# A layer of linear attention and feed-forward: another order of TensorE's blocks, the carried state as one identity product, epsilon on GpSimd

### Which function is being tuned?

```python
h = layernorm(x)                                     # eps 1e-5
q, k, v = h @ W_q.T, h @ W_k.T, h @ W_v.T            # 16 heads of 16
phi_q, phi_k = elu(q) + 1, elu(k) + 1
attn = tril(phi_q @ phi_k.T)                         # within a chunk
y = (attn @ v + phi_q @ S_prefix) / clip(attn.sum(-1) + phi_q @ z_prefix, 1e-6)
x = x + y @ W_o.T                                    # S, z: sums over all earlier chunks
h = layernorm(x)
h_prev = h shifted by one token
xr, xk = h_prev + mu_r * (h - h_prev), h_prev + mu_k * (h - h_prev)
x = x + sigmoid(xr @ W_r) * (relu(xk @ W_k) ** 2 @ W_v)
```

### What was edited?

TensorE does both attentions of a group behind the queries, then feed-forward keys, keys, values and gate without a break, then both turns; the output projection goes between the scores and the state products of the first tile, and the turning of x2 between those of the second. The second tile's attention has space of its own in `bank_kv`. The carried state is copied by ScalarE to `carry`, unmasked, and added by one product with the full identity instead of four with 32 of its columns each. GpSimd adds epsilon to the variance, which VectorE did. The orders of VectorE and ScalarE follow: shift and mixes of group i-2 are now at the start of pass i. The diff, cut to its core:

```diff
@@ banks
-        ps_y = [b[:, 0:HEADS * VW].rearrange("p (g w) -> p g w", w=VW)
-                for b in [bank_y] * (TILES * MACROS - 1) + [bank_kv]]
+        KVW = KB * CHUNKS * VW
+        ps_y = [bank_y[:, 0:HEADS * VW].rearrange("p (g w) -> p g w", w=VW),
+                bank_kv[:, KVW:KVW + HEADS * VW].rearrange("p (g w) -> p g w", w=VW)]
@@ gpsimd
-            def rstd(m, ve, out, done, signal):
-                pool.wait_ge(done, m + 1)
+            def rstd(m, mv, ve, out, done, summed, signal):
+                pool.wait_ge(done, TILES * (m + 1))
+                g.tensor_scalar(ve[:, :], mv[:, :, 1], LN_EPS, None, ALU.add).then_inc(summed, 1)
+                pool.wait_ge(summed, m + 1)
                 g.tensor_tensor(out[:, :], ve[:, :], minus_half[:, :], ALU.pow).then_inc(signal, 1)
@@ scalar
+            def keep_carry(m, t):
+                n = TILES * m + t
+                if carried(n):
+                    act.wait_ge(state_ready, n + 1)
+                    a.activation(carry[:, :, 0], ps_kv.rearrange("p b (c w) -> p b c w", c=CHUNKS)[:, :, CHUNKS - 1],
+                                 ACT.Copy).then_inc(carry_ready, 1)
...
             for i in range(MACROS):
+                if i >= 1:
+                    keep_carry(i - 1, 1)
                 raw(i, ps_q, q_relu, q_exp, pe_q, phi_q_ready, q_raw_ready)
+                if 2 <= i <= LAST:
+                    round_xk(i - 2)
                 if i >= 2:
+                    round_xr(i - 2)
                     relu_keys(i - 2)
                     square(i - 2)
-                    round_xr(i - 2)
-                    round_act(i - 2)
                 raw(i, ps_k, k_relu, k_exp, pe_k, phi_k_ready, k_raw_ready)
+                if i >= 2:
+                    round_act(i - 2)
+                values_for_state(i, (0, 1))
                 if i >= 1:
                     round_y(i - 1)
-                values_for_state(i)
+                values_for_state(i, (2, 3))
...
                 values_for_pairs(i, (2,))
+                keep_carry(i, 0)
                 if i >= 1:
                     keep_x2T(i - 1)
                 values_for_pairs(i, (3,))
-                if 1 <= i <= SPLIT:
-                    round_xk(i - 1)
@@ vector
-                dve.wait_ge(mv_sem, 2 * (m + 1))
-                v.tensor_scalar(ve[:, :], mv[:, :, 1], LN_EPS, None, ALU.add).then_inc(ve_sem, 1)
...
+                if i >= 2:
+                    time_shift(i - 2)
+                    mix(i - 2, mu_k_sb, xk, xk_hi_ready, xk_ready)
+                    mix(i - 2, mu_r_sb, xr, xr_hi_ready, xr_ready)
                 if i >= 1:
                     normalise(i - 1, 0)
                 if i >= 2:
-                    mix(i - 2, mu_r_sb, xr, xr_hi_ready, xr_ready)
+                    rest_xk(i - 2)
...
+                if i >= 3:
+                    residual(i - 3)
                 if i >= 1:
                     rest_y(i - 1)
                 if i + 1 < MACROS:
                     normal1(i + 1)
+                mask_scores(i, 0)
                 if i >= 2:
                     rest_act(i - 2)
-                if i >= 3:
-                    residual(i - 3)
                 if i >= 1:
                     residual1(i - 1)
                     statistics2(i - 1)
-                mask_scores(i, 0)
+                keep_state(i, 0)
                 if i >= 1:
                     normal2(i - 1)
-                keep_state(i, 0)
...
@@ tensor: state_products
+                if n >= 1 and carried(n - 1):
+                    pe.wait_ge(carry_ready, carries(n - 1))
...
-                    for g in range(SLOTS):
-                        last = mm(ps_kv[32 * g:32 * g + 32].rearrange("p b (c w) -> p b c w", c=CHUNKS),
-                                  ident[:, 32 * g:32 * g + 32],
-                                  before[:, :, g * VW:(g + 1) * VW].unsqueeze(2).to_broadcast([P, KB, CHUNKS, VW]),
-                                  start=False, stop=True, skip_group_check=True)
+                    last = mm(ps_kv.rearrange("p b (c w) -> p b c w", c=CHUNKS), ident[:, :],
+                              carry[:, :, :, :].to_broadcast([P, KB, CHUNKS, VW]),
+                              start=False, stop=True, skip_group_check=True)
@@ tensor: attend
-                elif m < LAST:
-                    pe.wait_ge(yn_ready, n)
                 else:
                     pe.wait_ge(state_ready, n + 1)
+                    if carried(n):
+                        pe.wait_ge(carry_ready, carries(n))
@@ tensor: the loop
                 queries(i)
                 if i >= 1:
                     attend(i - 1, 0)
+                    attend(i - 1, 1)
                 if i >= 2:
                     ffn_keys(i - 2)
-                if i >= 1:
-                    attend(i - 1, 1)
                 keys(i)
                 values(i)
-                if i >= 1:
-                    turn_y(i - 1)
                 if i >= 2:
                     ffn_gate(i - 2)
+                if i >= 1:
+                    turn_y(i - 1)
                 turn_keys(i)
-                if i >= 1:
-                    project_out(i - 1)
                 scores(i, 0)
+                if i >= 1:
+                    project_out(i - 1)
                 state_products(i, 0)
                 if i + 1 < MACROS:
                     turn_x(i + 1)
                 if i >= 2:
                     ffn_values(i - 2)
+                scores(i, 1)
                 if i >= 1:
                     turn_x2(i - 1)
-                scores(i, 1)
                 state_products(i, 1)
```

More of the change, by code:

```diff
@@ L111, in build @@
         state = sb("state", [P, STATES, KB, CHUNKS, SLOTS * VW])
+        carry = sb("carry", [P, KB, 1, VW])
         den = sb("den", [P, TILES, HEADS])
@@ L221, in build @@
         k_par_ready = sem("k_par_ready")
+        carry_ready = sem("carry_ready")
         q_raw_ready = sem("q_raw_ready")
@@ L276, in build, with carried, carries @@
         SPLIT = LAST - 1
+        def carried(n):
+            return (n + 1) % SEQ_TILES != 0
+        def carries(n):
+            return n + 1 - (n + 1) // SEQ_TILES
         def live(m):
@@ L356, in _ @@
             pool.wait_ge(const_ready, CONSTS)
-            rstd(0, ve1, rstd1, ve1_ready, rstd1_ready)
+            rstd(0, mv1, ve1, rstd1, mv1_ready, ve1_ready, rstd1_ready)
             for i in range(MACROS):
@@ L360, in _ @@
                 if i + 1 < MACROS:
-                    rstd(i + 1, ve1, rstd1, ve1_ready, rstd1_ready)
+                    rstd(i + 1, mv1, ve1, rstd1, mv1_ready, ve1_ready, rstd1_ready)
                 if i >= 1:
-                    rstd(i - 1, ve2, rstd2, ve2_ready, rstd2_ready)
+                    rstd(i - 1, mv2, ve2, rstd2, mv2_ready, ve2_ready, rstd2_ready)
                 if i == 0:
@@ L367, in _ @@
             for t in range(TILES):
+                pool.wait_ge(mv2_ready, TILES * LAST + 1 + t)
+                g.tensor_scalar(ve2[:, t:t + 1], mv2[:, t, 1:2], LN_EPS, None, ALU.add).then_inc(ve2_ready, 1)
                 pool.wait_ge(ve2_ready, LAST + 1 + t)
@@ L424, in keys_by_token, with values_for_state @@
                         ACT.Copy).then_inc(k_par_ready, 1)
-            def values_for_state(m):
+            def values_for_state(m, chunks):
                 act.wait_ge(pe_v, m + 1)
@@ L433, in values_for_state @@
                 heads = ps_v.rearrange("p t (h d) -> p t h d", d=DH)
-                for c in range(CHUNKS):
+                for c in chunks:
                     rows = slice(0, (c + 1) * CHUNK)
@@ L646, in statistics, with moments @@
                     v.bn_stats(stats[:, t], src[:, t]).then_inc(signal, 1)
-            def moments(m, stats, mv, ve, stats_sem, mv_sem, ve_sem):
+            def moments(m, stats, mv, stats_sem, mv_sem):
                 dve.wait_ge(stats_sem, 2 * (m + 1))
@@ L660, in statistics1 @@
                 statistics(x_sb[:, m % 4], stats1, stats1_ready)
-                moments(m, stats1, mv1, ve1, stats1_ready, mv1_ready, ve1_ready)
+                moments(m, stats1, mv1, stats1_ready, mv1_ready)
             def normal1(m):
@@ L715, in normalise @@
                 dve.wait_ge(pe_y, n + 1)
-                v.tensor_scalar(den[:, t], ps_y[n][:, :, DH], DEN_MIN, None, ALU.max).then_inc(den_ready, 1)
+                v.tensor_scalar(den[:, t], ps_y[t][:, :, DH], DEN_MIN, None, ALU.max).then_inc(den_ready, 1)
                 dve.wait_ge(den_ready, n + 1)
@@ L721, in normalise @@
                     dve.wait_ge(pe_yT, m)
-                v.tensor_tensor(yn[:, t], ps_y[n][:, :, 0:DH],
+                v.tensor_tensor(yn[:, t], ps_y[t][:, :, 0:DH],
                                 rden[:, t].unsqueeze(2).to_broadcast([P, HEADS, DH]),
@@ L744, in statistics2 @@
                 statistics(x2[:, m % 2], stats2, stats2_ready)
-                moments(m, stats2, mv2, ve2, stats2_ready, mv2_ready, ve2_ready)
+                moments(m, stats2, mv2, stats2_ready, mv2_ready)
             def normal2(m):
```

(34 more changed lines are left out.)

### What did one profiled run look like?

One profiled execution on the slowest core, in us unless ns is written; L12 is line 12 of the kernel. 1 busy time (PEld: TensorE's weight loads), 2 busy tenths in 40 slices (PEclk: granted clock), 3 DMA queues, 4 the chain that ended last, 5 costly groups with the idle time before them and its releaser, 6 DMA issues.

```text
span 174.8 us, 7583 instructions; the slowest of 8 cores (171.8 to 174.8 us)
## 1 busy us (share of the span) xinstructions
PE 162.5 (93%) x3260; PEld 145.4 (83%) x3260; DVE 140.8 (81%) x381; ACT 123.4 (71%) x301; POOL 32.3 (19%) x38
## 2 busy tenths in 40 slices
PE   5689987898999999999999999999999999999892
PEld 5579876787899889988998899878998999767691
DVE  5557577798986998899889988898799976889863
ACT  8627999697469957897589866974699479724350
POOL 5104122301060105110421023100601040100200
PEclk9978999999999999999999999999999999999999
DMA  4791000001000000030003000300010001001011
GB/s 132 195 273 60 4 6 4 2 13 55 4 0 4 4 4 6 0 124 4 4 2 124 4 4 0 118 11 0 4 56 11 6 0 41 28 4 57 3 56 67
DMA packets 6849, 6.52 MB, mean 37 GB/s; under 512 B 928, under 2 KB 6816, under 8 KB 6816
## 3 DMA queue, kind: packets, MB, share of 16 engines
q1 hardware_dynamic: 6816, 6.03, 11.7%
HBM read 3.93 MB, written 2.10 MB: 35 GB/s over the span
## 4 chain that ended last, share of the span: by engine, by line
PE 73%; issue 9%; DVE 8%; DMA 5%; POOL 3%; SPq 1%; POOLq 0%; ACT 0%
PE bank L995 20%; PE bank L1004 12%; PE bank_scores L1109 6%; PE bank_y L1145 6%; PE bank_y L1133 5%; DMA w_nat<-in_L_attn_W_v_dram 5%; PE bank_kv L1081 4%; PE bank_y L1004 4%; PE bank L1174 3%; POOL rstd L336 2%; PE bank L1034 2%; PE bank L1064 1%; PE bank_kv L1087 1%; PE bank L1155 1%; DVE stats L646 1%
## 5 line engine op out<-in xcount | busy, mean ns | idle before, releaser
L443 ACT ACTIVATE v_pair<-bank 32x128 f32<-32x128 f32 x128 | 35.0, 274 | 2.9
L343 POOL TENSOR_TENSOR q_par<-phi_q,par_mask 128x1024 f32<-128x1024 f32 x8 | 15.1, 1894 | 66.6 <-DVE phi_q L683 66.6
L336 POOL TENSOR_TENSOR rstd<-ve,minus_half 128x2 f32<-128x2 f32 x15 | 12.6, 843 | 48.4 <-DVE ve L655 48.3
L436 ACT ACTIVATE v_state<-bank 32x512 f32<-32x512 f32 (+3 forms) x32 | 16.1, 576 | 0.1
L995 PE MATMUL bank<-xT_hi,w_hi 128*128 128x256 f32 x64 | 14.8, 314 | 0.6 <-DVE xT_lo L675 0.6
L1109 PE MATMUL bank_scores<-q_par,phi_k 32*32 32x64 f32 x1024 | 13.9, 222 | 0.1
L1109 PEld LDWEIGHTS bank_scores<-q_par,phi_k 32*32 32x32 f32 x1024 | 11.2, 103 | 2.8 <-issue 1.8
L995 PE MATMUL bank<-xT_lo,w_hi 128*128 128x256 f32 x64 | 13.4, 293 | 0.0
L693 DVE TENSOR_TENSOR probs<-bank_scores,causal 128x512 f32<-128x512 f32 x16 | 11.0, 689 | 3.0 <-PE bank_scores L1109 3.0
L995 PE MATMUL bank<-xT_hi,w_lo 128*128 128x256 f32 x64 | 13.3, 291 | 0.0
L995 PEld LDWEIGHTS bank<-xT_hi,w_hi 128*128 128x128 f32 x64 | 10.2, 198 | 2.7 <-issue 1.3
(11 more groups left out here) (195 smaller groups left out, 442.8 us busy)
## 6 DMA issues: line engine op xcount, KB each, us to landing
x_sb<-in_L_attn_x_dram SPq DMA_DIRECT2D x8, 256.0 KB, 4.7
out_dram<-out_sb SPq DMA_DIRECT2D x7, 256.0 KB, 2.2
w_nat<-in_L_attn_W_q_dram SPq DMA_DIRECT2D x1, 256.0 KB, 3.5
w_nat<-in_L_attn_W_k_dram SPq DMA_DIRECT2D x1, 256.0 KB, 7.0
w_nat<-in_L_attn_W_v_dram SPq DMA_DIRECT2D x1, 256.0 KB, 7.9
w_nat<-in_L_attn_W_o_dram SPq DMA_DIRECT2D x1, 256.0 KB, 8.5
w_nat<-in_L_ffn_W_r_dram SPq DMA_DIRECT2D x1, 256.0 KB, 8.7
w_nat<-in_L_ffn_W_k_dram SPq DMA_DIRECT2D x1, 256.0 KB, 8.9
```

The costliest lines, as they stand in the source:

```text
L336: g.tensor_tensor(out[:, :], ve[:, :], minus_half[:, :], ALU.pow).then_inc(signal, 1)
L343: g.tensor_tensor(q_par[:, m % 2].rearrange("p b g r q -> p (b g) r q"), phi_q[:, :, :].rearrange("p b (g q) -> p (b g) q", q=CHUNK).unsqu ...
L436: a.activation(v_state[rows, m % 2, :, c, :, 0:DH], heads[rows], ACT.Copy).then_inc(v_ready, 1)
L443: a.activation(v_pair[key_rows(slot, c), m % 2, c].rearrange("p t b r s w -> p (t b) r s w")[:, :, :, slot, 0:DH], pairs[c * CHUNK:(c + 1) ...
```

### How fast was the old version?

| | before |
|---|---|
| median of 3 runs | 176.02 us (175.7 to 188.91) |
| the profiled execution's time | 176.85 us |
| its span, slowest core | 174.8 us (cores 171.8 to 174.8) |
| TensorE busy | 162.5 us, 93%, 3260 matmuls |
| VectorE busy | 140.8 us, 81% |
| ScalarE busy | 123.4 us, 71% |
| GpSimd busy | 32.3 us, 19% |

### What did the forecast say?

It took TensorE's nearly unbroken stream and its waits as the bound: 0.3 us a group net, 2 us over seven groups, half a microsecond at the end, some gained by the freed bank; 176.0 + 1 to 2, predicted 177.2 us (173.0 to 181.5).

### Faster or slower?

Change in run time: +5.3%.

| | before | changed |
|---|---|---|
| time, ratio with its 95% interval | 1 | 1.0526 [1.042, 1.0632] |
| median | 176.15 us | 190.35 us |
| undisturbed timings | 175.7, 176.0 and 176.3 us | 184.54 and 185.99 us |
| span of the profiled core | 174.8 us | 184.3 us |
| TensorE, VectorE busy | 162.5, 140.8 us | 166.3, 142.7 us |

The kernel became 5.3% slower. Two of the four timings behind the changed kernel's median had one die at a lower clock; the ratio leaves them out, so 185.3 us, the mean of the other two, is the time to compare with.

The account below looks back on a forecast made before the run.

Parts of the forecast that it names:

- Joining the keys and the gate saves 0.16 and 0.1 us: On TensorE, joining feed-forward keys to the keys and gate to the values saves about 0.16 and 0.1 us.
- What gave it back: On TensorE, scores parted from state products, by output projection or turning of x2, give 0.1 to 0.2 us back.
- The full identity product costs nothing: Carried state on TensorE: two records of 136 columns take 0.23 us, as four column groups did; no change.
- The keys wait 0.4 us for their rest: Feed-forward keys could start at 4.1 us, but their rest ends about 4.5 us in: 0.4 us of wait.
- Epsilon on GpSimd brings 0.4 us more to the turning of x2: A GpSimd operation ahead of the 0.69 us power adds 0.4 us on the way to the turning of x2.
- 0.3 us a group net, over seven groups: Whole loop: losses partly overlap, leaving 0.3 us net a group, 2 us over seven groups.
- the half microsecond at the end: At the kernel's end, half a microsecond of loss besides the seven groups' 2 us.
- Some is gained by the freed bank: The freed bank gains some time, no size given, set against the losses in the sum.
- The strongest way to end slower, 0.7 us a group and 181 us: New waits add up, VectorE being nearly full: 0.7 us a group, 181 us; slower by over 2% had chance 0.23.

### Why was the prediction wrong?

It said 177.2 us, at most 181.5, and no change beyond 2%. The kernel became slower by 5.3%, about 9 us.

**The main cause.** The new order makes TensorE wait on VectorE's in-order list at places that the old order kept clear of it. With the order alone (carried state by four products and epsilon on VectorE as before) the kernel was 2.75% slower, 4.8 us, and a steady pass took 19.28 us for 18.44. In a steady pass of the full change TensorE stood idle 0.59 us ahead of the four joined blocks, for the rest of the feed-forward keys' input, and 0.19 us ahead of the output projection, for the rest of y, while VectorE itself stood idle 1.58 us because y is turned only behind the joined blocks. The new order also put VectorE's rest of the gate's input beside GpSimd's product of 1.89 us, where it took 1.77 us and not 0.69. That stop cost nothing as long as the other waits stood: in the changed kernel with the statistics moved ahead of it the operation took 0.83 us, and a pass stayed at 19.50 us. On the chain VectorE's share of the span rose from 8% to 31%, and TensorE's fell from 73% to 40%.

The joined blocks by themselves are not the cause. From the order alone, with three places mended, the kernel ran at 173.74 us, 1.3% faster than the one before, with the feed-forward keys still joined to keys and values and both attentions together. The mends were: the keys' rest ahead of the first normalisation, with the gate's mixes behind it (a pass from 19.28 to 19.14 us); the second half of the pass as before, on all engines (19.17 us, but the last pass from 20.29 to 18.66); the statistics ahead of the gate's rest (18.24 us). The ratios went 1.0275, 1.0218, 1.019 and 0.987; only the last step is clear of their intervals. The second mend takes back a part of TensorE's new order, so what is shown for VectorE's list is the first and the third. Whether the new second half could be had without loss is open: no run kept it together with the third mend and the carried state as before.

**The second cause, a third of the loss.** In the very first pass the state products waited 2.23 us for ScalarE's first copy of the carried state, which stood behind its value copies, and the next block of twelve ran at a granted clock of 0.52, near the 1.2 GHz level, so that it took 2.8 us and not 1.8. With this first copy alone moved up in ScalarE's list the wait was 0.40 us, the clock 1.00 and the kernel at 182.1 us, 3.2 us faster than the changed one. Two cores had the long wait and kept the full clock; against them the low clock cost 1.3 us, so the wait itself cost about 1.8.

Point by point:

- *Joining the keys and the gate saves 0.16 and 0.1 us.* Right. From start to start the four blocks took 1.62, 1.52, 1.44 and 1.52 us before, and 1.52, 1.42, 1.44 and 1.48 after: 0.24 us less. What gave it back was under-sized at 0.1 to 0.2 us: with the waits taken off, the two scores blocks took 1.74 us for 1.57, and the turns of y and of the keys, now side by side, 0.97 us for 0.72. TensorE's own work in a pass did not shrink.
- *The full identity product costs nothing.* Wrong in two ways. The state products with it took 0.95 us from their start to the next work, against 0.84, so 0.1 us twice a pass; undoing it, with its copies, took 0.10 us off a pass. And the product needed a copy by another engine, for which the sum had no term. The first copy's place in ScalarE's list, the 3.2 us above, was the largest term missing from it.
- *The keys wait 0.4 us for their rest.* The mechanism was right, the size 0.59 us. But the prediction took this wait for a cost by itself. With VectorE's operation out of the way the wait moved: 0.39 us when only the gate's mixes went behind, and with the rest ahead of the normalisation none, but then 0.20 us ahead of the gate. The step that failed was to take TensorE's stream for the bound and to add up waits one at a time, while VectorE's list closes a loop around the pass.
- *Epsilon on GpSimd brings 0.4 us more to the turning of x2.* Over-sized. VectorE's wait for the power grew from 0.20 to 0.52 us, but with epsilon back on VectorE a pass fell by only 0.13 us, about 0.8 us in all.
- *0.3 us a group net, over seven groups.* A steady pass grew by 1.06 us and the last one by 1.86. The terms named came to 0.4 + 0.4 - 0.15 = 0.65 us; the prediction halved them as overlapping, and no row stood behind that. Unhalved, over seven groups and with the half microsecond at the end, they make 5.1 us, or 181. In the last pass, as we read the lists, nothing of a next group hides the path from the output projection over statistics and power to x2; what is measured is that with the second half put back it fell from 20.29 to 18.66 us.
- *Some is gained by the freed bank.* Not shown by itself: with the first copy mended, the pass of the second group took 17.8 us against 18.5 before, but more than the bank differs there.
- *The strongest way to end slower, 0.7 us a group and 181 us.* This was the true direction, still too mild, and given a chance of 0.23.

What stays open: why two of the eight cores drained at a granted clock of 0.82 and 0.83 in the profile of the changed kernel, 1.4 us longer than before. The other six drained as before in that same execution, so the change is not shown to cause it.

### What carries over to other kernels?

When TensorE's blocks are regrouped, draw the loop that the in-order lists of the other engines close around them, and ask for each joined block which rest or copy gates it and what TensorE does between making an operand and using it; a wait that is taken away there usually shows the next one, so the mends have to be counted together. A handshake with another engine that is added to a hot product also has a first time: look up where its first instance stands in that engine's list during the start. Put VectorE's operations with two SBUF inputs outside GpSimd's long ones where VectorE's list is on the chain: here that was 1.08 us of VectorE a pass.

### What was not expected of the hardware?

VectorE's subtraction of two SBUF tensors (128x512) took 0.68 to 0.69 us alone, and 1.77 us in all six passes of the changed kernel, where it began 0.67 us into GpSimd's 1.89 us product of SBUF tensors: it started at 108.58 us, GpSimd ended at 109.80, and it ended at 110.35, 0.55 us later, as if it had only then begun. Started 0.96 us later, at 109.54 us, beside the same product in the changed kernel with the statistics ahead, it ended at 110.37 all the same. In the one pass of the kernel before in which the two met it took 1.19 us, and again ended 0.55 us after GpSimd. The statistics of VectorE, with one SBUF input, took 0.74 us beside the same GpSimd operation and were not held. The Trainium skill, page "SBUF — State Buffer", section "SBUF: two separate sides", says that the port pair shared by the two engines is an exclusive lock, taken for a whole instruction by a VectorE operation with two SBUF inputs against a GpSimd operation that reads SBUF; by that rule, the trace agrees. Whether the stop costs anything depended on the list: in the kernel with joined blocks and the old second half, stepping around it brought 3.2% (1.019 to 0.987); in the changed kernel, where VectorE idles later anyway, 184.5 us against 185.3, within the intervals.

TensorE's clock fell after one wait of 2.2 us in the first pass, but not on every core. In the four kernels traced with this wait (the changed one, and with the mixes moved, with epsilon back and with the statistics ahead) the granted clock over the block behind it was 0.50 to 0.63 on 24 of 32 cores and 1.00 on the other eight. With a wait of 0.40 us at this place, or of 0.6 us ahead of the block (the kernel before and the one with four products again), it was 1.00 on all 24 cores. Where it fell in the changed kernel, the low clock cost 1.3 us on top of a wait that cost 1.8.
